# Two-layer GNN kernel: dense chunks prepared first in each step, the adjacency sum cleared in two parts, slot and offset tables computed later

## The chip, the core and the metric

The kernel runs on one core of one Trainium2 chip. The metric is the device time of one launch in microseconds (us). Engines are named as in the profile: PE is TensorE (PEld its weight loads), DVE is VectorE, ACT is ScalarE, POOL is GpSimd, SP is SyncE. Each engine has a queue of its own and works it strictly in order; engines wait for each other through semaphores.

## The reference

```python
edge_index = jnp.stack([src, dst])                 # 53125 edges, 3125 nodes, 256 features
h = jnp.maximum(_layernorm(x, axis=-1), 0.0)
x = x + _L0_gnn_ref(h, edge_index, edge_weight, ...)
h = jnp.maximum(_layernorm(x, axis=-1), 0.0)
x = x + _L1_gnn_ref(h, weight, gamma, beta, src, dst, edge_type_8)

# _L0_gnn_ref
score = X @ pool_p / norm(pool_p)
top_vals, perm = top_k(score, f)                   # 256 of 3125 rows, in order
X_tilde = X[perm] * tanh(top_vals)[:, None]
W = GRU cell(X_tilde, initial_weight)              # 256 x 256
deg = segment_sum(ew, col); dinv = rsqrt(deg)
out = segment_sum((dinv[row] * ew * dinv[col])[:, None] * (X @ W)[row], col)

# _L1_gnn_ref
all_h = einsum('ni,rio->nro', h, weight)           # 8 relations
agg = segment_sum(all_h[src, rel], dst)
out = batch norm of agg over the nodes, with gamma and beta
```

The edges are sorted by destination.

## The kernel before, in words

Work is divided into groups of four windows of 512 edges (26 groups). The first layer sums features over the edges before it multiplies by the new weight W: a `sum_window` on PE (L1479) multiplies gathered source rows by a one-hot matrix of the destinations, and DVE adds the result into `acc` (`add_sums`, L883). The rows come by indirect DMAs that POOL issues (L404), four for each window, into a ring of four window places. ACT sends POOL the indices of a window once PE is done with that place of the ring (`stage`, L516).

**Ranking stage (about 92 to 213 us).** The top 256 nodes are found by counting, for each tile of 125 nodes, how many scores are larger. DVE compares a tile with all scores (`compare_tile`, L891), PE counts (L1489), DVE ranks and makes one-hot rows (L914), PE picks the rows (L1497). Windows of groups 1 to 5 are summed in between. Before the first comparison DVE computes in the kernel before a block of small tables (L952 to L1001) on one partition: offsets for the windows (`off_i`), numbers of passes, bases, and `slot_i`, which says in which step of the dense stage a finished node tile may be handled. It ends with the signal `z_ready`.

**State stage (about 213 to 241 us).** PE computes the GRU gates from the picked rows, ACT the sigmoids and tanh, DVE the products (L1044 to L1055), which give `w_new`. Then DVE makes the inputs of the dense chunks (L1063 to L1083). Group 6 is summed in between, and DVE makes the one-hot matrices of group 7 (`hot`, L865 and L870).

**Dense stage (about 241 to 642 us).** It consists of four long stretches, which are a loop, and a short one. A long stretch has 12 steps, numbered 0 to 11, each with one `sum_window`. Beside them it handles one group of four windows (16 blocks of 128 edges) without gathers: for a chunk (one window, four blocks) DVE makes one-hot factors (`prepare`: three comparisons at L1114, then L1120 and L1123). PE multiplies them to a piece of the adjacency matrix (`build`, L1565, blocks 0 to 15). DVE adds each piece into `by_src` (`add_by_src`, L1134), an adjacency sum of 25 x 140 columns. Then PE multiplies the hidden rows by that sum (the product, L1588, 50 products over steps 8 to 11), and DVE adds the result into `acc` (L1167). ACT clears `by_src` for the next stretch (L573). The plan LONG lists which step prepares which chunk (0: c0, 2: c1, 4: c2, 5: c3) and which blocks a step builds; SHORT is the plan of the short stretch, with 8 steps.

Finished node tiles are handled in pairs of steps, where `slot_i` says so. In an even step ACT ends the tile before (`norm_relu`, L536), if there was one, and copies the new tile (`take_tile`, L526). In the odd step PE multiplies it by W (`times_w`, L1552), DVE adds and normalizes (`norm_stats`, L1090 to L1099), and ACT takes a root (L531). In the next even step DVE does `norm_scale` (L1103, L1105), for which `norm_relu` waits.

The waits that the prediction uses: `build` of block b needs the chunk prepared and the addition of block b-2 done, since two PSUM banks take turns. `add_by_src(b)` needs the build. `add_sums` of a step needs its `sum_window`. PE's order in a step is sum, `times_w`, builds, product pieces. DVE's order is `add_sums`, `hot`, `norm_scale` or `norm_stats`, additions, `prepare`.

After the short stretch the node tiles that are left (two in the profiled run) are handled one after the other, h goes out to `table2`, and the second layer runs (from about 665 us) with POOL's gathers and PE's products (L1626, L1639).

## Time and profile before

| | |
|---|---|
| median of 3 runs | 1247.52 us (1242.06 to 1248.81) |
| the profiled execution | 1241.8 us, span 1239.8 us |
| mean granted PE clock | 0.785 of full speed |
| busy over the span | PE 76%, PEld 70%, POOL 62%, DVE 53%, ACT 27% |
| chain that ended last, by engine | PE 34%, issue 18%, POOL 16%, DVE 16%, DMA 7% |

The first two rows are device times. The span goes from the first to the last instruction; 2.0 us of the execution lie outside it. The granted clock is the speed that PE was allowed, 1.00 being 2.4 GHz and 0.50 being 1.2 GHz. "Issue" in the chain is time in which an engine waited for nothing that the profile shows.

### The profile page before, as it was taken

What the parts mean: (1) busy time and instruction counts of PE and PEld (TensorE: products, weight loads), DVE (VectorE), ACT (ScalarE), POOL (GpSimd) and SP (SyncE); (2) the same over time, 40 slices, a digit from 0 to 9 for tenths busy, and PEclk for the clock granted to TensorE, in tenths of its full rate; (3) what the DMA queues carried; (4) which work ended last, traced back from release to release, by engine and by line L of the source; (5) the groups of instructions that cost most, each with busy time, mean ns of one, the idle gap of its engine ahead of it and who ended that gap; (6) DMA issues with size and microseconds to landing.
All of it is one profiled execution on the core that took longest, in us unless ns stands there. A gap on an engine that the chain in (4) does not pass through costs nothing.

```text
span 1239.8 us, 21246 instructions
## 1 busy us (share of the span) xinstructions
PE 937.0 (76%) x6113; PEld 872.3 (70%) x6114; DVE 655.8 (53%) x1680; ACT 329.7 (27%) x732; POOL 764.6 (62%) x776
## 2 busy tenths in 40 slices
PE   0657999688778779877772677778787878788775
PEld 0546999577768669766672677778787878788774
DVE  7837666564464662655612454545454555554544
ACT  4852354222423423213233011111111111111112
POOL 1274677764655646646305777777777777777760
PEclk9755578655757658557575999998989898988998
DMA  9352233332322323223104333333333333333323
GB/s 209 114 152 58 83 98 104 104 90 69 86 85 82 97 72 90 85 68 90 56 5 123 101 106 106 99 101 102 102 103 100 104 103 101 103 101 102 100 87 105
DMA packets 55433, 119.03 MB, mean 96 GB/s; under 512 B 14040, under 2 KB 30768, under 8 KB 55246
## 3 DMA queue, kind: packets, MB, share of 16 engines
q0 software_dynamic: 36096, 98.61, 27.6%
q1 hardware_dynamic: 18754, 18.88, 5.7%
q10 hardware_dynamic: 520, 0.85, 0.2%
q8 instruction: 22, 0.36, 0.1%
q14 instruction: 41, 0.33, 0.1%
HBM read 108.68 MB, written 9.61 MB: 95 GB/s over the span
## 4 chain that ended last, share of the span: by engine, by line
PE 34%; issue 18%; POOL 16%; DVE 16%; DMA 7%; DVEq 4%; ACT 2%; SPq 2%; POOLq 0%; ACTq 0%
POOL ring L404 16%; PE bank L1479 9%; PE bank L1626 7%; DMA ring<-table,idx_now 6%; PE bank L1588 6%; PE bank L1639 4%; DVE scr_b L1120 3%; PE bank L1497 3%; DVE scr_b L1123 2%; DVE gru_t L1134 2%; PE bank L1489 2%; PE bank L1565 2%; DVEq L299 1%; PE bank L1552 1%; DMA h<-_gnn_initial_weight_dram 1%
## 5 line engine op out<-in xcount | busy, mean ns | idle before, releaser
L404 POOL DMA_INDIRECT ring<-table,idx_now x752 | 747.8, 994 | 350.7 <-issue 214.4
L1626 PE MATMUL bank<-hots,ring 128*128 128x128 f32 x1664 | 233.2, 299 | 126.0 <-DMA ring<-table,idx_now 103.8
L1626 PEld LDWEIGHTS bank<-hots,ring 128*128 128x128 f32 x1664 | 217.2, 211 | 138.4 <-issue 69.3
L1287 DVE TENSOR_TENSOR scr_b<-scr_b,bank 128x256 f32 x416 | 175.5, 422 | 252.6 <-PE bank L1626 202.2
L1479 PEld LDWEIGHTS bank<-hots,ring 128*128 128x128 f32 x1344 | 235.5, 268 | 21.9 <-issue 17.6
L1479 PE MATMUL bank<-hots,ring 128*128 128x40 f32 x1344 | 231.8, 348 | 16.7 <-DMA ring<-table,idx_now 16.7
L1639 PE MATMUL bank<-scr_b,scr_a 128*128 128x140 f32 x1664 | 216.8, 287 | 1.5 <-DVE scr_b L1287 1.5
L1639 PEld LDWEIGHTS bank<-scr_b,scr_a 128*128 128x128 f32 x1664 | 210.1, 195 | 1.7 <-DVE scr_b L1287 1.7
L641 ACT ACTIVATE idx_now<-src_t 128x4 int32 (+1 forms) x104 | 21.6, 208 | 466.5 <-PE bank L1626 466.5
L1565 PE MATMUL bank<-scr_b 128*125 128x325 bf16 x240 | 76.7, 485 | 66.4 <-DVE gru_t L1134 33.7
L1565 PEld LDWEIGHTS bank<-scr_b 128*125 128x125 bf16 x240 | 47.7, 222 | 90.9 <-issue 43.2
L883 DVE TENSOR_TENSOR acc<-acc,bank 128x80 f32 x84 | 20.0, 238 | 153.0 <-PE bank L1479 130.0
L1247 DVE TENSOR_TENSOR hots<-iota,z_t 128x512 f32<-128x512 f32 x108 | 74.7, 694 | 13.6 <-DVE scr_b L1287 3.1
L1588 PE MATMUL bank<-gru_t,scr_a 125*128 125x140 f32 x500 | 71.4, 306 | 0.3 <-DVE gru_t L1134 0.3
L1588 PEld LDWEIGHTS bank<-gru_t,scr_a 125*128 125x128 f32 x500 | 69.3, 210 | 1.0 <-issue 0.4
L531 ACT ACT_TABLE_LOAD x25 | 32.1, 1283 | 136.0 <-DVE ln L1099 136.0
L1552 PE MATMUL bank<-w_new,scr_b 128*125 128x256 f32 x100 | 45.7, 603 | 29.6 <-ACT scr_b L526 29.6
L516 ACT ACTIVATE idx_now<-src_t 128x4 int32 (+1 forms) x84 | 17.4, 207 | 155.3 <-PE bank L1479 155.0
L1134 DVE TENSOR_TENSOR gru_t<-gru_t,bank 125x325 f32 x80 | 39.5, 494 | 34.5 <-issue 16.8
L634 ACT ACTIVATE scr_b<-iota 128x2240 f32<-128x2240 f32 x26 | 53.7, 2068 | 3.4 <-issue 3.3
L1552 PEld LDWEIGHTS bank<-w_new,scr_b 128*125 128x125 f32 x100 | 26.5, 294 | 35.1 <-ACT scr_b L526 31.1
L516 ACT ACT_TABLE_LOAD x27 | 34.6, 1283 | 51.5 <-PE bank L1479 51.5
(283 smaller groups left out, 769.2 us busy)
## 6 DMA issues: line engine op xcount, KB each, us to landing
ring<-table,idx_now POOLq DMA_INDIRECT x752, 2.7
table<-scr_a SPq DMA_DIRECT2D x5, 560.0 KB
table<-h_sb SPq DMA_DIRECT2D x25, 112.0 KB
out_dram<-x_sb SPq DMA_DIRECT2D x5, 448.0 KB
scr_a<-in_L_gnn_weight_dram SPq DMA_DIRECT2D x2, 1024.0 KB, 7.1
x_sb<-in_x_dram SPq DMA_DIRECT2D x1, 1568.0 KB
scr_b<-score_row SPq DMA_DIRECT2D x1, 1367.2 KB
x_sb<-in_x_dram SPq DMA_DIRECT2D x1, 1232.0 KB
```

Source lines behind the costliest of these rows:

```text
L404: pool.indirect_dma_start(ring[:, BPW * v + k, :], None, table, bass.IndirectOffsetOnAxis(ap=idx_now[:, v, k:k + 1], axis=0),).then_inc(ga ...
L516: act.activation(idx_now[:, v, :], src_t[:, :, ds(coming * WPI + v, 1)].rearrange("p k a -> p (k a)"), ACT.Copy).then_inc(idx_ready[0], 1)
L634: act.activation(z_sum[par], iota[:, 0:GW].unsqueeze(1).broadcast_to([P, H * NREL, GW]), ACT.Copy, scale=0.0).then_inc(z_cleared, 1)
L1134: dve.tensor_tensor(at, at, bank[6 + b % 2][0:T, 0:NT * ZD].rearrange("p (h w) -> p h w", h=NT), ALU.add).then_inc(d_added, 1)
L1247: dve.tensor_tensor(z_hot[:, v, :, :], iota[:, 0:NZ].unsqueeze(1).broadcast_to([P, BPW, NZ]), z_t[:, :, ds(i * WPI + v, 1)].broadcast_to([ ...
L1287: dve.tensor_tensor(at, at, bank[s // 2][:, 256 * (s % 2):256 * (s % 2) + 256].rearrange("p (m w) -> p m w", w=ZW), ALU.add).then_inc(z_ad ...
L1479: last = pe.matmul(win[v][:, h, :], ring[:, BPW * v + k, P * h:P * (h + 1)], onehot[:, v, k, :], start=(k == 0), stop=(k == BPW - 1))
L1552: last = pe.matmul(bank[4][0:T, 0:F], s_tile[:, h, :], w_new[:, h, :], start=(h == 0), stop=(h == H - 1))
L1565: last = pe.matmul(bank[6 + b % 2][0:T, 0:NT * ZD], lo_hot[c % 2][:, b, q, :], hi_hot[c % 2][:, b, :, :].rearrange("p h w -> p (h w)"), st ...
L1588: last = pe.matmul(bank[5][:, GW * h:GW * (h + 1)], hp[0:T, hi, P * h:P * (h + 1)], by_src[0:T, hi, :], start=(hi == 0), stop=(hi == NT - 1))
L1626: last = pe.matmul(bank[s // 2][:, 256 * (s % 2) + P * h:256 * (s % 2) + P * (h + 1)], ring[:, BPW * v + k, P * h:P * (h + 1)], z_hot[:, v ...
L1639: last = pe.matmul(bank[4 + h][:, 0:GW], wr[:, k, F * r + P * h:F * r + P * (h + 1)], z_sum[par][:, NREL * k + r, :], start=(r == 0 and k ...
```

## The change

Three things are changed.

1. In every step of the dense stage DVE runs `prepare` ahead of `add_sums`, `hot`, the normalization and the additions, where it ran it behind them. In LONG the chunks keep their steps. In SHORT chunk 1 stays in step 0, and chunks 2 and 3 are put in steps 2 and 3 in place of 1 and 2, which is the same place in DVE's queue as before.
2. ACT clears `by_src` in two parts (1820 and 1680 columns instead of 3500). The first follows a new signal `dense_half`, which PE gives once it has used the first 13 of the 25 parts for the last time; the second follows `d_product` as before.
3. The block of tables (L952 to L1001, up to `z_ready`) stands behind the one-hot matrices of group 7 in the state stage, ahead of the GRU products, instead of ahead of the first comparison.

```diff
-SHORT = dict(prep={0: [0, 1], 1: [2], 2: [3]},
+SHORT = dict(prep={0: [0, 1], 2: [2], 3: [3]},
...
+        d_half = sem("dense_half")
...
-            def clear_by_src():
-                act.activation(by_src, iota[:, 0:GW].unsqueeze(1).broadcast_to([P, NT, GW]), ACT.Copy,
+            def clear_by_src(a, b):
+                act.activation(by_src[:, a:b, :], iota[:, 0:GW].unsqueeze(1).broadcast_to([P, b - a, GW]), ACT.Copy,
                                scale=0.0).then_inc(d_cleared, 1)
...
+                    if q == len(coming) * WPI - 1:
+                        act.wait_ge(d_half, d + 1)
+                        act.sem_inc(gate_a, 1)
+                        clear_by_src(0, 13)
                 act.wait_ge(d_product, d + 1)
                 act.sem_inc(gate_a, 1)
-                clear_by_src()
+                clear_by_src(13, NT)
...
                     add_sums(i, v, base)
-            row = "p (i v) -> p i v"
...
-            dve.sem_inc(z_ready, 1)
             dve.wait_ge(scores_in, 32)
             for t in COMPARED_FIRST:
                 compare_tile(t)
...
                 dve.tensor_tensor(rz[:, m, :], bank[4 + m][:, :], gh[m][:, 0:2 * F], ALU.add).then_inc(rz_in, 1)
                 add_hot(GRU_IT, FIRST_IT, 2 + m, base)
+            row = "p (i v) -> p i v"
...
+            dve.sem_inc(z_ready, 1)
             for m in range(H):
                 dve.wait_ge(rz_ready, m + 1)
...
             def add_by_src(d, b, off):
                 n = d * 16 + b
                 if b == 0:
-                    dve.wait_ge(d_cleared, d + 1)
+                    dve.wait_ge(d_cleared, d * 2 + 2)
...
                     if v == 0:
                         base = load_bases(its[q // WPI])
+                    for c in plan["prep"].get(q, []):
+                        prepare(d * WPI + c, c)
                     if coming[q // WPI] is None:
                         add_sums(m, v, base)
...
                         add_by_src(d, b, off[b % BPW])
-                    for c in plan["prep"].get(q, []):
-                        prepare(d * WPI + c, c)
                 base, = dense_loader(dense_base[0:1, ds(dense_it, 1)])
...
                                          by_src[0:T, hi, :], start=(hi == 0), stop=(hi == NT - 1))
+                        if x == NT + 12:
+                            last.then_inc(d_half, 1)
```

DVE's queue around the GRU products, in the kernel before: the last one-hot matrix (`hots`) of group 7, and the GRU products directly behind it.

```order
L883 TENSOR_TENSOR acc<-acc,bank3 128x2x40
L865 TENSOR_TENSOR hots<-iota_w,rel_t 128x160
L870 TENSOR_TENSOR hots<-hots,ew_t 128x160
L1049 TENSOR_TENSOR scr_b<-scr_b,hots 128x256
L1050 TENSOR_TENSOR scr_b<-scr_b,bank6 128x256
```

The same place in the changed kernel, where the line numbers are its own.

```order
L889 TENSOR_TENSOR acc<-acc,bank3 128x2x40
L871 TENSOR_TENSOR hots<-iota_w,rel_t 128x160
L876 TENSOR_TENSOR hots<-hots,ew_t 128x160
L1001 TENSOR_TENSOR oh_rank<-block_row,group_f 1x104 x4
L1004 TENSOR_SCALAR off_i<-oh_rank 1x416
L1006 TENSOR_REDUCE z_flag<-oh_rank 1x1
```

The whole block, 38 rows that end with the second cast into `slot_i`, has moved there.

DVE's queue in a long stretch at the end of step 5, in the kernel before: `prepare` of chunk 3 ends (L1120, L1123), then comes `add_sums` of step 6, which reads bank2.

```order
L1117 REGISTER_ALU
L1118 ISA
L1120 ISA
L1120 TENSOR_TENSOR scr_b<-scr_b,ew_parts 128x1500
L1123 TENSOR_TENSOR scr_b<-scr_b 128x1300
L883 ISA
L883 TENSOR_TENSOR acc<-acc,bank2 128x2x40
```

The same place in the changed kernel: the additions of blocks 9 and 10 (L1140), then `add_sums` of step 6 (L889).

```order
L1140 TENSOR_TENSOR gru_t<-gru_t,bank7 125x25x13
L1138 REGISTER_ALU
L1140 ISA
L1140 TENSOR_TENSOR gru_t<-gru_t,bank6 125x25x13
L889 ISA
L889 TENSOR_TENSOR acc<-acc,bank2 128x2x40
```

`prepare` of chunk 3 no longer stands between the addition of block 10 and `add_sums` of step 6; it stands ahead of `add_sums` of step 5. PE's queue holds the same instructions in the same order in both kernels.

## Rows read from the trace of the kernel before

**Rows 1.** Timeline, DVE, 91 to 101 us (start us, us, engine line op, out<-in, count [idle before <-releaser]).

```profile
91.60 0.24 DVE L883 TENSOR_TENSOR acc<-acc,bank 128x80 f32 x1 [11.66 <-PE bank L1479]
91.88 0.89 DVE L952 TENSOR_TENSOR oh_rank<-block_row,group_f 1x104 f32<-1x104 f32 x4
...
99.53 0.17 DVE L1001 CAST slot_i<-slot_f 1x28 int32<-1x28 f32 x1
99.86 3.47 DVE L891 TENSOR_SCALAR_CACHE_REDUCE scr_b<-scr_b,score 125x3125 bf16<-125x3125 f32 x1 [0.16 <-DVE slot_i L1001]
```

**Rows 2.** Timeline, PE, from 97 us.

```profile
97.71 2.94 PE L1479 MATMUL bank<-hots,ring 128*128 128x40 f32 x16
108.42 2.69 PE L1489 MATMUL bank<-ones_b,scr_b 125*125 125x1 bf16 x24 [7.77 <-DVE gru_t L940]
```

**Rows 3.** Stretch 90 to 92 us; last come granted clock, DMA share, GB/s.

```profile
90.00:92.00 2.00, 2.00 (x8) 1.68 (x8) 0.36 (x2) 0.19 (x2) 1.39 (x3) 0.50 0.34 100
```

**Rows 4.** Timeline, DVE, state stage.

```profile
228.46 0.32 DVE L870 TENSOR_TENSOR hots<-hots,ew_t 128x160 f32<-128x160 f32 x1
228.70 0.42 DVE L1049 TENSOR_TENSOR scr_b<-scr_b,hots 128x256 f32<-128x256 f32 x1
...
241.07 0.24 DVE L883 TENSOR_TENSOR acc<-acc,bank 128x80 f32 x1 [2.70 <-issue]
```

**Rows 5.** Timeline, DVE, third long stretch.

```profile
411.25 0.24 DVE L883 TENSOR_TENSOR acc<-acc,bank 128x80 f32 x1 [3.98 <-issue]
...
413.19 0.21 DVE L1105 TENSOR_SCALAR ln<-ln 125x1 f32<-125x1 f32 x1
...
416.27 1.51 DVE L1123 TENSOR_TENSOR scr_b<-scr_b 128x1300 bf16<-128x1300 bf16 x1
...
419.47 0.48 DVE L1090 SCALAR_TENSOR_TENSOR x_sb<-bank,dinv,x_sb 125x256 f32 x1
...
437.62 0.24 DVE L883 TENSOR_TENSOR acc<-acc,bank 128x80 f32 x1 [0.77 <-PE bank L1479]
...
450.29 0.50 DVE L1134 TENSOR_TENSOR gru_t<-gru_t,bank 125x325 f32 x1 [0.77 <-issue]
...
452.68 0.68 DVE L1114 TENSOR_TENSOR scr_b<-iota_b,src_lo 128x500 bf16<-128x500 bf16 x1
...
457.39 0.24 DVE L883 TENSOR_TENSOR acc<-acc,bank 128x80 f32 x1 [0.24 <-DVE scr_b L1123]
...
459.90 0.49 DVE L1134 TENSOR_TENSOR gru_t<-gru_t,bank 125x325 f32 x1 [0.37 <-issue]
```

**Rows 6.** Timeline, PE, third long stretch.

```profile
414.68 2.07 PE L1552 MATMUL bank<-w_new,scr_b 128*125 128x256 f32 x4 [4.50 <-ACT scr_b L526]
417.91 1.89 PE L1565 MATMUL bank<-scr_b 128*125 128x325 bf16 x6 [1.16 <-DVE scr_b L1123]
...
450.85 1.07 PE L1565 MATMUL bank<-scr_b 128*125 128x325 bf16 x3 [2.86 <-DVE gru_t L1134]
451.71 3.47 PE L1479 MATMUL bank<-hots,ring 128*128 128x40 f32 x16
...
460.45 1.07 PE L1565 MATMUL bank<-scr_b 128*125 128x325 bf16 x3 [2.10 <-DVE gru_t L1134]
```

**Rows 7.** Timeline, ACT, third long stretch.

```profile
413.62 0.60 ACT L536 ACTIVATE h_sb<-x_sb,ln  x1
```

**Rows 8.** Timeline, PE, second long stretch, step 8.

```profile
385.17 1.90 PE L1479 MATMUL bank<-hots,ring 128*128 128x40 f32 x16
```

**Rows 9.** Timeline, DVE, start of the short stretch.

```profile
574.58 0.24 DVE L883 TENSOR_TENSOR acc<-acc,bank 128x80 f32 x1 [1.27 <-PE bank L1479]
```

**Rows 10.** Timeline, ACT, end of the short stretch.

```profile
641.96 1.28 ACT L573 ACT_TABLE_LOAD   x1 [3.90 <-PE bank L1588]
643.25 3.12 ACT L573 ACTIVATE gru_t<-iota 128x3500 f32<-128x3500 f32 x1
...
647.68 0.41 ACT L526 ACTIVATE scr_b<-acc 128x250 f32 x1
```

More of the change, by code:

```diff
@@ L597, in stretch @@
                             count_tile()
+                    if q == len(coming) * WPI - 1:
+                        act.wait_ge(d_half, d + 1)
+                        act.sem_inc(gate_a, 1)
+                        clear_by_src(0, 13)
                 act.wait_ge(d_product, d + 1)
                 act.sem_inc(gate_a, 1)
-                clear_by_src()
+                clear_by_src(13, NT)
             act.wait_ge(w_ready, 2)
             act.wait_ge(gates_ready, 4)
-            clear_by_src()
+            clear_by_src(0, 13)
+            clear_by_src(13, NT)
             act.wait_ge(rank_used, NT)
@@ L949, in _, with add_hot @@
                     add_sums(i, v, base)
+            dve.wait_ge(scores_in, 32)
+            for t in COMPARED_FIRST:
+                compare_tile(t)
+            keep_old_gates(1)
+            dve.wait_ge(tanh_ready, 1)
+            before = COMPARED_FIRST
+            for i in range(START, GRU_IT):
+                base = load_bases(i)
+                for v in range(WPI):
+                    add_sums(i, v, base)
+                    at = (i - START) * WPI + v
+                    tiles = COMPARED[at] if at < len(COMPARED) else []
+                    if tiles:
+                        compare_tile(tiles[0])
+                    for t in before:
+                        if t < NT - 1:
+                            add_counts(t)
+                    for t in tiles[1:]:
+                        compare_tile(t)
+                    before = tiles
+                    if at in RANKED:
+                        rank_tiles(*RANKED[at])
+                    for t in HOT_RANKS.get(at, []):
+                        hot_rank(t)
+            dve.wait_ge(rank_used, NT)
+            dve.tensor_copy(xt[:, 0, :], bank[6][:, 0:F]).then_inc(xt_kept, 1)
+            dve.tensor_copy(xt[:, 1, :], bank[7][:, 0:F]).then_inc(xt_kept, 1)
+            dve.sem_inc(hot_step, GRU_IT * WPI)
+            dve.sem_inc(hot_ready[0], GRU_IT * WPI)
+            base = load_bases(GRU_IT)
+            def add_hot(m, coming, v, base):
+                add_sums(m, v, base)
+                hot(m + 1, coming, v)
+            dve.wait_ge(gh_kept, 2)
+            add_hot(GRU_IT, FIRST_IT, 0, base)
+            add_hot(GRU_IT, FIRST_IT, 1, base)
+            for m in range(H):
+                dve.wait_ge(gates_ready, 2 * m + 1)
+                dve.tensor_tensor(rz[:, m, :], bank[4 + m][:, :], gh[m][:, 0:2 * F], ALU.add).then_inc(rz_in, 1)
+                add_hot(GRU_IT, FIRST_IT, 2 + m, base)
             row = "p (i v) -> p i v"
@@ L1002, in _ @@
             dve.sem_inc(z_ready, 1)
-            dve.wait_ge(scores_in, 32)
-            for t in COMPARED_FIRST:
-                compare_tile(t)
-            keep_old_gates(1)
-            dve.wait_ge(tanh_ready, 1)
-            before = COMPARED_FIRST
-            for i in range(START, GRU_IT):
-                base = load_bases(i)
-                for v in range(WPI):
-                    add_sums(i, v, base)
-                    at = (i - START) * WPI + v
-                    tiles = COMPARED[at] if at < len(COMPARED) else []
-                    if tiles:
-                        compare_tile(tiles[0])
-                    for t in before:
-                        if t < NT - 1:
-                            add_counts(t)
-                    for t in tiles[1:]:
-                        compare_tile(t)
-                    before = tiles
-                    if at in RANKED:
-                        rank_tiles(*RANKED[at])
-                    for t in HOT_RANKS.get(at, []):
-                        hot_rank(t)
-            dve.wait_ge(rank_used, NT)
-            dve.tensor_copy(xt[:, 0, :], bank[6][:, 0:F]).then_inc(xt_kept, 1)
-            dve.tensor_copy(xt[:, 1, :], bank[7][:, 0:F]).then_inc(xt_kept, 1)
-            dve.sem_inc(hot_step, GRU_IT * WPI)
-            dve.sem_inc(hot_ready[0], GRU_IT * WPI)
-            base = load_bases(GRU_IT)
-            def add_hot(m, coming, v, base):
-                add_sums(m, v, base)
-                hot(m + 1, coming, v)
-            dve.wait_ge(gh_kept, 2)
-            add_hot(GRU_IT, FIRST_IT, 0, base)
-            add_hot(GRU_IT, FIRST_IT, 1, base)
-            for m in range(H):
-                dve.wait_ge(gates_ready, 2 * m + 1)
-                dve.tensor_tensor(rz[:, m, :], bank[4 + m][:, :], gh[m][:, 0:2 * F], ALU.add).then_inc(rz_in, 1)
-                add_hot(GRU_IT, FIRST_IT, 2 + m, base)
             for m in range(H):
```

## The prediction

> **What bounds the kernel now.** I read the chain of waits first. It names PE for 34% and DVE and POOL for 16% each, so no engine bounds the whole and each stage is read by itself in the timelines. Three places matter.
>
> At the start of the ranking stage DVE is the bound. It ends the last addition of group 0 at 91.84 us and then works on the tables from 91.88 until the first comparison at 99.86 [rows 1]. PE ends a window at 100.65 and idles 7.77 us for DVE, until 108.42 [rows 2]. The DMAs carry 100 GB/s from 90 us on [rows 3], which is about the stream of gathers alone, and the comparison shows no wait for a DMA; so the scores lay ready at 91.9.
>
> In the state stage DVE writes the last one-hot matrix from 228.46 and starts the GRU products (L1049) at 228.70, with no gap between [rows 4]. From there until `add_sums` of the first stretch at 241.07 it has one short "issue" gap and waits for no engine.
>
> In a long stretch (the third stands for all; its start S is 411.25) DVE is nearly full until the addition of block 11 at 459.90. It waits once for PE, 0.77 us at 437.62, of which 0.3 is there at every such place [rows 5]. PE waits for DVE several times in that part: 1.16, 2.86 and 2.10 us [rows 6]. From build 13 at 460.45 PE is the bound, with sums, builds and the product until the end of the stretch. So what sets a stretch is when DVE has added block 11, after which build 13 follows at once.
>
> **Tables moved (part 3).** In front the whole 7.98 us (91.88 to 99.86) leave DVE's path. PE's window ends at 100.65 all the same. From the first comparison to PE's start DVE needs 108.42 - 99.86 = 8.6 us [rows 1, 2], so PE could start at 91.9 + 8.6 = 100.5, and its idle of 7.77 us shrinks to about 0.1: a gain of 7.7. Behind it the ranking stage shifts as a whole; POOL's gathers follow PE's windows. In the state stage the block stands where DVE has no idle time [rows 4], so 8.0 us come back, and PE and ACT wait for `z_ready` and `w_new` meanwhile; POOL, which asks for `z_ready` only behind all gathers of the layer, ends the gathers at hand and then waits for ACT. Net +0.3 us. The bounds: -7.7 if something else than DVE set the start of the dense stage, +8.0 if the front gain is not realised. I take +0.3, since both rows show DVE without a wait.
>
> **`prepare` first in the long stretches (part 1).** No instruction is added; DVE's load in a stretch is the same. What changes is what a wait is covered by. PE's order in steps 5 and 6 is builds 8, 9, 10, then the sum of step 6, then builds 11, 12, 13. Build 10 needs block 8 added. In the kernel before the addition of block 8 starts at 450.29, build 10 at 450.85, the sum of step 6 at 451.71 and ends at about 455.0; DVE meanwhile prepares chunk 3 from 452.68 and finds the sum long ready at 457.39 [rows 5, 6]. That `prepare` is the cover. Now it runs before block 8 is added: it costs 457.39 - 452.68 = 4.7 us with its gap, and the wait at 437.62 falls away (0.5). Block 8 starts at 450.29 + 4.7 - 0.5 = 454.5 and is done at 455.0; build 10 takes 0.86 (450.85 to 451.71), so it ends at 455.9; the sum takes 3.3, so 459.2; from `add_sums` of step 6 to the addition of block 11 it is 459.90 - 457.39 = 2.5, so 461.8 instead of 459.90. That is +1.9 us for a stretch, and DVE idles about 2.5 us at step 6. The bounds: if the sum ran at full clock (1.7 instead of 3.3) it would be +0.3; if nothing fell away at 437.62, +2.4.
>
> A second wait appears where a tile of the stretch before is still open. At the start of the third stretch `norm_scale` ends at 413.40, ACT's `norm_relu` starts at 413.62, and PE's `times_w` at 414.68, 1.3 us behind `norm_scale` [rows 5 to 7]. `norm_scale` now stands behind `prepare` of chunk 0, 4.8 us later, at 418.2. Then `times_w` runs from 419.4 to 421.5, and `norm_stats` of step 1, which waits for it and stood at 419.47, comes 2.0 us later; everything on DVE behind it too. Queued on PE behind `times_w` are builds 0 and 1: 421.5 instead of 417.91. The trace shows this open tile at the start of stretches 2 and 3; stretch 1 has no tile before it, and stretch 4 follows a stretch without a tile in its last step. The bounds are 0 (if DVE had slack later) and 2.0 for each; since DVE is full, I take 2.0. In steps 3 and 5 `norm_scale` is late as well, but DVE has the additions of the step (and in step 5 a `prepare`) between it and `norm_stats`; with 1.3 us to `times_w` and 2.1 for it, this comes out at the time when DVE gets there, so I cost it at nothing.
>
> Sum for the long stretches: 4 x 1.9 + 2 x 2.0 = +11.6 us, with bounds of 4 x 0.3 = +1.2 and 4 x 2.4 + 4 x 2.0 = +17.6.
>
> **Short stretch.** DVE waits 1.27 us for a window at its start [rows 9]; `prepare` fills that. Later chunks keep their place in the queue. -1.2 us (bounds -1.3 and 0).
>
> **Clearing in two parts (part 2).** In the long stretches ACT's clearing ends earlier in some, but the first addition of a stretch stands 8 us behind it on DVE, and where ACT has an open tile it now waits for `norm_scale`: 0. At the end of the short stretch it is on the path: table load at 641.96, 3.12 us of clearing from 643.25, then another load and the next tile at 647.68 [rows 10]. With the first load and 1820 of 3500 columns done under the product, up to 1.28 + 1.62 = 2.9 us go. What is late next are the branches by which ACT and DVE pass over the block for further passes; a similar jump leaves DVE idle 3.98 us at 411.25 [rows 5]. Bounds -2.9 and 0; I take -1.5, the middle.
>
> **Sum.** +0.3 + 11.6 - 1.2 - 1.5 = +9.2 us. The profiled execution took 1241.8 us, so it would be 1251.0; the median is 5.7 above that execution, so from the median 1256.7. That execution is as fast as the fastest run shown, so the true level before is likely a little under the median; I say 1255. About 0.5% (6 us) is what a measurement of this kernel can tell from no change.
>
> **A rule on the clock.** A sum of 16 matmuls takes 3.47 us at half clock in the third stretch [rows 6] and 1.90 us at full clock in step 8 of the second, behind a `times_w` and two builds without a gap [rows 8]. The change puts `times_w` and the builds of steps 3 and 5 back to back as well. The Trainium skill, "TensorE: Matmul & The Clock Gate", Part 1, says that the throttled state is the default and that activity releases it. By that rule the clock could rise earlier, which is the third rival below; by the rows of steps 5 and 6 a wait of over 5 us would still stand between build 9 and build 10, ahead of the sums that count.
>
> **The rivals.**
> 1. *It hides.* The idle time at step 6 and the wait for `times_w` are taken up by slack that I have not seen, so that the stretches cost no more than their lower bound of +1.2. Then 1247.5 + 0.3 + 1.2 - 1.2 - 1.5 = 1246. For it: DVE's load is unchanged. Against it: 459.90 leads straight to 460.45 in [rows 5, 6].
> 2. *The table block hides (faster).* If the start of the dense stage were set by gathers or PE, the front gain of 7.7 would stay. With rival 1 for the stretches: 1246 - 8.0 = 1238. It decides where the block costs DVE less than 4 us at its new place. Against it: [rows 4].
> 3. *The clock rises earlier (faster).* If in each long stretch the sums of steps 6, 7 and 8 ran at full clock, 3 x 1.6 = 4.8 us would go four times: 1255 - 19 = 1236.
> 4. *Every stretch waits more.* A tile is open at all four starts, and `times_w` of steps 3 and 5 holds DVE too: the upper bound of +17.6 instead of +11.6, and nothing from the clearing: 1255 + 6.0 + 1.5 = 1262.5.
>
> **How the numbers follow.** The forecast has 0.50, rival 1 0.25, rivals 2 and 3 together 0.14, rival 4 0.11. The forecast's own range is 1249 to 1261; 3 points of its 50 lie under the bound of +0.5%, as 0.25 of rival 1 do. Faster 0.14, same 0.28, slower 0.58. The range reaches into rivals 1 and 4: 1244 to 1264.
>
> **What would show it.** In the trace of the changed kernel: the first comparison at about 92 us, PE's idle before 101 us gone, and the dense stage beginning on DVE at the same time as before, about 241 us, within 1 us. In each long stretch an idle of DVE of 2 to 3 us before `add_sums` of step 6, waiting for PE; in stretches 2 and 3 an idle of 2 us before `norm_stats` of step 1. The distance from S to the addition of block 11 is 48.65 us now and would be 50.5 (52.5 in stretches 2 and 3). The forecast falls if that distance stays under 49.5, if the sum of step 6 takes 1.9 us, or if DVE begins the dense stage several us earlier than before.

## The result and the profile after

| | before | changed |
|---|---|---|
| median | 1244.79 us (1241.06 to 1248.81, 4 runs) | 1257.11 us (1255.78 to 1261.17, 4 runs) |
| the profiled execution | 1241.8 us, span 1239.8 us | 1256.69 us, span 1254.9 us |
| mean granted PE clock | 0.785 | 0.794 |

The ratio is 1.0104, 95% interval 1.0059 to 1.0149: the change costs 12.9 us (7.3 to 18.5). A second set of 12 runs gave 1.0106 (1.0066 to 1.0147). The forecast was 1255 us and slower.

The page of the changed kernel: the work is the same, and the shares of the chain hardly differ. The page alone does not say where 15 us went.

```profile
span 1254.9 us, 21254 instructions
PE 923.0 (74%) x6113; PEld 863.7 (69%) x6114; DVE 655.9 (52%) x1680; ACT 329.5 (26%) x738; POOL 769.7 (61%) x776
...
PE 37%; issue 17%; POOL 17%; DVE 14%; DMA 7%; DVEq 3%; ACT 3%; SPq 2%; POOLq 0%; ACTq 0%
```

Line numbers of the changed kernel are one higher than before up to L574 and six higher from L871 on (up to the table block). The two traces are compared below by place. The marks are the last `add_sums` of group 0, the last cast ahead of the dense stage (into `ew_parts`), and the DVE addition that ends each stretch (L1167 before, L1173 after).

| part of the span | before | changed | difference |
|---|---|---|---|
| up to the last addition of group 0 | 91.60 | 89.83 | -1.8 |
| from there to the last cast of the dense inputs | 146.54 | 149.83 | +3.3 |
| stretch 1 | 85.08 | 87.41 | +2.3 |
| stretch 2 | 83.60 | 92.02 | +8.4 |
| stretch 3 | 83.39 | 88.26 | +4.9 |
| stretch 4 | 82.66 | 85.66 | +3.0 |
| short stretch | 69.48 | 67.59 | -1.9 |
| from there to the end | 597.45 | 594.30 | -3.2 |

The sum is +15.1 us, the difference of the spans. The first row lies ahead of everything that was changed, so its -1.8 us belongs to the execution and not to the change.

**Front.** DVE's timeline of the changed kernel (start us, us, engine line op, out<-in, count [idle before <-releaser]):

```profile
89.83 0.24 DVE L889 TENSOR_TENSOR acc<-acc,bank 128x80 f32 x1 [10.19 <-PE bank L1485]
90.10 3.47 DVE L897 TENSOR_SCALAR_CACHE_REDUCE scr_b<-scr_b,score 125x3125 bf16<-125x3125 f32 x1
...
98.44 0.69 DVE L945 COPY gru_t<-bank 128x512 f32<-128x512 f32 x1 [0.94 <-PE bank L1449]
```

and PE's:

```profile
89.42 3.76 PE L1444 MATMUL bank<-gru_t 128*128 128x512 f32 x4
93.11 2.07 PE L1445 MATMUL bank<-brow,ones 1*128 1x512 f32 x2
...
98.27 3.64 PE L1485 MATMUL bank<-hots,ring 128*128 128x40 f32 x16
101.70 2.48 PE L1495 MATMUL bank<-ones_b,scr_b 125*125 125x1 bf16 x22
```

The first comparison follows the last addition directly, where [rows 1] had the tables between them, and the idle time of 7.77 us ahead of the counts [rows 2] is gone. But from the last addition to the counts it is 11.87 us against 16.82 before (101.70 - 89.83 and 108.42 - 91.60): 4.9 us are gained, not 7.7, because PE's own work is now the later of the two. Its matmuls of the old gates and the window behind them all run at half clock here (2.07 us at 93.11, 3.64 us at 98.27). In [rows 2] the window took 2.94 us, at a clock that had risen.

**State stage.** DVE's timeline of the changed kernel:

```profile
221.79 0.32 DVE L876 TENSOR_TENSOR hots<-hots,ew_t 128x160 f32<-128x160 f32 x1
222.03 0.93 DVE L1001 TENSOR_TENSOR oh_rank<-block_row,group_f 1x104 f32<-1x104 f32 x4
...
230.44 0.43 DVE L1055 TENSOR_TENSOR scr_b<-scr_b,hots 128x256 f32<-128x256 f32 x1 [0.22 <-DVE slot_i L1050]
...
242.38 0.68 DVE L1120 TENSOR_TENSOR scr_b<-iota_b,src_lo 128x500 bf16<-128x500 bf16 x1 [2.48 <-issue]
```

The block stands in the open for 8.4 us (222.03 to 230.44), which [rows 4] gave reason to expect. The dense stage begins at 242.38, 1.3 us later than in [rows 4], and 3.1 us later when both are counted from the last addition of group 0.

**Third long stretch.** DVE's timeline of the changed kernel:

```profile
419.09 0.45 DVE L1173 TENSOR_TENSOR acc<-acc,bank 128x280 f32 x1 [0.80 <-PE bank L1594]
423.32 0.68 DVE L1120 TENSOR_TENSOR scr_b<-iota_b,src_lo 128x500 bf16<-128x500 bf16 x1 [3.78 <-issue]
...
433.86 0.48 DVE L1096 SCALAR_TENSOR_TENSOR x_sb<-bank,dinv,x_sb 125x256 f32 x1 [2.29 <-PE bank L1558]
...
469.33 0.50 DVE L1140 TENSOR_TENSOR gru_t<-gru_t,bank 125x325 f32 x1 [0.79 <-issue]
...
474.43 0.24 DVE L889 TENSOR_TENSOR acc<-acc,bank 128x80 f32 x1 [2.85 <-PE bank L1485]
...
476.93 0.49 DVE L1140 TENSOR_TENSOR gru_t<-gru_t,bank 125x325 f32 x1 [0.37 <-issue]
```

and PE's:

```profile
449.29 2.34 PE L1485 MATMUL bank<-hots,ring 128*128 128x40 f32 x16
...
452.32 1.87 PE L1485 MATMUL bank<-hots,ring 128*128 128x40 f32 x16
...
469.88 1.08 PE L1571 MATMUL bank<-scr_b 128*125 128x325 bf16 x3 [5.81 <-DVE gru_t L1140]
470.75 3.47 PE L1485 MATMUL bank<-hots,ring 128*128 128x40 f32 x16
```

Both waits that were forecast are there: 2.29 us ahead of `norm_stats` of step 1 (`times_w` is late), and 2.85 us ahead of `add_sums` of step 6, where [rows 5] had 0.24. They are the same in the second stretch; in the first and fourth only the one at step 6 is of that size. On PE the wait ahead of build 10 has grown from 2.86 [rows 6] to 5.81 us, and the sum of step 6 behind it is again at half clock.

### The profile page after: what moved, and what is told of

Its sections match the earlier page's. It is cut to its first block, busy times and chain, and to the rows that moved or that the text cites. A ratio compares the mean times of both kernels' runs of the same rounds, so it can differ in the third digit from the quotient of the medians.

```text
span 1254.9 us, 21254 instructions
## 1 busy us (share of the span) xinstructions
PE 923.0 (74%) x6113; PEld 863.7 (69%) x6114; DVE 655.9 (52%) x1680; ACT 329.5 (26%) x738; POOL 769.7 (61%) x776
## 4 chain that ended last, share of the span: by engine, by line
PE 37%; issue 17%; POOL 17%; DVE 14%; DMA 7%; DVEq 3%; ACT 3%; SPq 2%; POOLq 0%; ACTq 0%
POOL ring L405 17%; PE bank L1485 10%; PE bank L1634 7%; PE bank L1594 6%; DMA ring<-table,idx_now 5%; PE bank L1647 4%; DVE scr_b L1126 3%; PE bank L1503 3%; DVE scr_b L1129 2%; PE bank L1558 2%; PE bank L1571 2%; PE bank L1495 2%; DVE gru_t L1140 1%; DVEq L300 1%; DMA h<-_gnn_initial_weight_dram 1%
## 5 line engine op out<-in xcount | busy, mean ns | idle before, releaser
L1634 PE MATMUL bank<-hots,ring 128*128 128x128 f32 x1664 | 235.9, 302 | 122.7 <-DMA ring<-table,idx_now 104.4
L1634 PEld LDWEIGHTS bank<-hots,ring 128*128 128x128 f32 x1664 | 219.9, 213 | 134.4 <-issue 89.7
L1485 PEld LDWEIGHTS bank<-hots,ring 128*128 128x128 f32 x1344 | 221.9, 255 | 28.0 <-issue 25.9
L1485 PE MATMUL bank<-hots,ring 128*128 128x40 f32 x1344 | 218.7, 336 | 22.9 <-DMA ring<-table,idx_now 11.8
L1571 PE MATMUL bank<-scr_b 128*125 128x325 bf16 x240 | 70.1, 452 | 55.7 <-DVE gru_t L1140 48.4
L889 DVE TENSOR_TENSOR acc<-acc,bank 128x80 f32 x84 | 20.0, 238 | 151.7 <-PE bank L1485 142.8
L1571 PEld LDWEIGHTS bank<-scr_b 128*125 128x125 bf16 x240 | 46.1, 209 | 74.0 <-DVE gru_t L1140 55.9
L1140 DVE TENSOR_TENSOR gru_t<-gru_t,bank 125x325 f32 x80 | 39.5, 494 | 33.8 <-issue 16.8
```

What stands on the lines that cost most here:

```text
L1140: dve.tensor_tensor(at, at, bank[6 + b % 2][0:T, 0:NT * ZD].rearrange("p (h w) -> p h w", h=NT), ALU.add).then_inc(d_added, 1)
L1485: last = pe.matmul(win[v][:, h, :], ring[:, BPW * v + k, P * h:P * (h + 1)], onehot[:, v, k, :], start=(k == 0), stop=(k == BPW - 1))
L1571: last = pe.matmul(bank[6 + b % 2][0:T, 0:NT * ZD], lo_hot[c % 2][:, b, q, :], hi_hot[c % 2][:, b, :, :].rearrange("p h w -> p (h w)"), st ...
L1634: last = pe.matmul(bank[s // 2][:, 256 * (s % 2) + P * h:256 * (s % 2) + P * (h + 1)], ring[:, BPW * v + k, P * h:P * (h + 1)], z_hot[:, v ...
```

## The experiments

Each was timed against the kernel before on the same chip. Differences in us are the ratio times the median of the kernel before in that call (1243.8, 1244.7 and 1243.5 us). Beside the times I use one distance that is read from each trace: from the end of the stretch before (L1167; for stretch 1 from the last cast to `ew_parts`) to the start of the addition of block 11. It holds all that DVE does while it is the bound. The rest, from block 11 to the end of the stretch, is PE's; below it is called the tail.

| distance to block 11, stretches 1 to 4 | us |
|---|---|
| before, first profile | 51.5, 53.8, 53.1, 53.1 |
| before, second profile | 51.5, 53.9, 53.2, 53.1 |
| changed, first profile | 54.1, 58.5, 57.8, 55.6 |
| changed, second profile | 54.1, 58.6, 58.1, 55.7 |
| tables late alone | 51.8, 54.1, 53.5, 53.6 |
| `prepare` first alone | 54.5, 59.1, 58.3, 55.9 |
| the same, chunk 3 late | 51.8, 56.2, 56.0, 53.4 |
| the same, chunk 0 late | 54.2, 56.7, 55.9, 55.7 |

| block 11 to the end, stretches 1 to 4 | us |
|---|---|
| before, both profiles | 33.6 and 33.7, 29.8, 30.3, 29.6 |
| changed, both profiles | 33.4 and 33.3, 33.5, 30.4 and 30.3, 30.1 and 30.0 |
| `prepare` first alone | 29.8, 31.5, 29.9, 29.7 |
| tables late alone | 29.8, 31.5, 30.5, 29.4 |
| clearing in two parts alone | 29.8, 31.5, 30.8, 29.9 |
| chunk 3 late | 33.5, 29.8, 31.0, 29.8 |
| chunk 0 late | 33.5, 29.8, 30.8, 30.2 |

The first table repeats within 0.3 us between two profiles of one kernel. The kernel with the tables late alone, whose dense stage is the program of before, lies 0.1 to 0.5 us above it in each stretch, 1.5 us in sum. Differences larger than that can be read from single profiles. The second table needs more care, as will be seen.

**The three parts, one at a time**

*Part 1 alone, `prepare` first*, with the plan SHORT as in the change.

```diff
+                    for c in plan["prep"].get(q, []):
+                        prepare(d * WPI + c, c)
                     if coming[q // WPI] is None:
...
-                    for c in plan["prep"].get(q, []):
-                        prepare(d * WPI + c, c)
```

> The kernel before with part 1 alone: prepare first in every step (LONG and SHORT), the table block and the clearing as before. Theory A, the terms on record: 4 x 1.9 + 2 x 2.0 - 1.2 = +10.4 us. Theory B, read from the trace of the changed kernel (its long stretches are 18.8 us longer in sum, 8.4 of them in the second, the short one is 1.9 shorter): +16.9 us. If the long stretches are longer only because the table block and the clearing shifted something, it comes out under +6. In the trace: an idle of DVE of 2.5 to 3 us before add_sums of step 6 in every long stretch. If the half clock in step 8 of the second stretch belongs to part 1, the sum there takes 3.47 us and not 1.90.

Measured: ratio 1.0154 (1.0123 to 1.0185), +19 us (15 to 23). The distances to block 11 grow by 3.0, 5.2, 5.2 and 2.8 us, in sum 16.2. The recorded +10.4 lies under the interval, +16.9 in it. No other part alone shows a loss that is clear of the noise, so part 1 is what costs the time. In the second stretch `add_sums` of step 6 waits on DVE, and PE's sum of step 8 runs at full clock:

```profile
378.80 0.24 DVE L883 TENSOR_TENSOR acc<-acc,bank 128x80 f32 x1 [2.85 <-PE bank L1479]
389.12 1.88 PE L1479 MATMUL bank<-hots,ring 128*128 128x40 f32 x16
```

So the half clock in step 8, which the changed kernel shows, did not come with part 1 alone in this profile.

*Part 3 alone, the table block in the state stage.* The block of L952 to L1001 and its signal are cut out ahead of the first comparison and put in front of the GRU products.

> The kernel before with part 3 alone: the table block in the state stage. Theory A, on record: 7.7 us gained in front, 8.0 lost behind, +0.3 us. Theory B, from the trace of the changed kernel: only 4.9 gained in front, since PE's old gates and its next window run at half clock there, and 8.4 lost behind, about +3.1 us. In the trace the two differ in PE's old gates after the last window of group 0: part of them at full clock (B false) or all at half clock (B right).

Measured: 1.0014 (0.9991 to 1.0036), +1.7 us (-1.1 to +4.5). The interval holds both values. The trace has all of PE's old gates at half clock, and 11.88 us from the last addition to the counts, as in the changed kernel. Behind the counts single profiles do not settle the rest. From the last addition of group 0 to the last cast this profile takes 155.0 us, and the two of the changed kernel, with the same program in that part, take 149.8 and 146.6 us. The kernel before takes 146.5 and 148.2 us in its two profiles. In the ranking stage the same sum of 16 matmuls takes 3.47 us in this profile (from 145.72 us) and 1.88 in the first one of the changed kernel (from 146.73).

*Part 2 alone, the clearing in two parts.*

```diff
-                clear_by_src()
+                clear_by_src(13, NT)
```

with the first part and its signal as in the change.

> The kernel before with part 2 alone: the clearing in two parts. Theory A, on record: -1.5 us (bounds -2.9 and 0), all at the end of the short stretch. Theory B, from the trace of the changed kernel: -2.6 us at that place. The long stretches are to keep their lengths in both. Rival: in the long stretches times_w of step 1 also comes earlier, and they get shorter, in sum -4 us or more.

Measured: 0.9986 (0.9958 to 1.0015), -1.7 us (-5.2 to +1.9), which does not tell the theories apart. The trace does. ACT at the end of its short stretch:

```profile
635.30 1.28 ACT L574 ACT_TABLE_LOAD   x1 [1.04 <-PE bank L1594]
636.60 3.21 ACT L574 ACTIVATE gru_t<-iota 128x1820 f32<-128x1820 f32 x2
639.97 1.28 ACT L527 ACT_TABLE_LOAD   x1 [0.16 <-issue]
641.26 0.41 ACT L527 ACTIVATE scr_b<-acc 128x250 f32 x1
```

The stretch ends on DVE at 638.55, so the load and the first part lie under the product. The tile copy starts 2.71 us behind that end; in [rows 10] it starts 5.33 us behind the end of the stretch, which was at 642.35. That is -2.6 us. The distances to block 11 are those of the kernel before (51.5, 53.9, 53.1, 53.0), so the rival that the long stretches get shorter is out.

**The two terms of part 1**

*Chunk 3 late.* Taken from the kernel with `prepare` first alone; only the chunk of step 5 goes back to the end of its step.

```diff
-LONG = dict(prep={0: [0], 2: [1], 4: [2], 5: [3]},
+LONG = dict(prep={0: [0], 2: [1], 4: [2]}, late={5: [3]},
```

> As the run with prepare first alone, but chunk 3 of the long stretches is prepared at the end of step 5, where the kernel before has it; the other three chunks come first in their steps. Theory A (the cover of the sum of step 6 is what is lost, 1.9 us in each long stretch): 4 x 1.9 = 7.6 us better than with all chunks first, so about +2.8 against the kernel before by the terms on record. Rival C (the wait before norm_stats of step 1 and its like in steps 3 and 5 are the main loss): within 2 us of the run with all chunks first. In the trace DVE should not wait for PE before add_sums of step 6.

Measured: 1.0057 (1.0038 to 1.0076), +7.1 us (4.7 to 9.5), 12 us better than with all chunks first. Block 11 is back by 2.6, 2.9, 2.3 and 2.5 us, in sum 10.4: this is the larger term, and rival C is out. DVE in the third stretch of this kernel:

```profile
454.82 0.68 DVE L1115 TENSOR_TENSOR scr_b<-iota_b,src_lo 128x500 bf16<-128x500 bf16 x1
...
459.52 0.24 DVE L884 TENSOR_TENSOR acc<-acc,bank 128x80 f32 x1 [0.24 <-DVE scr_b L1124]
```

With `prepare` behind the additions the sum of step 6 runs under it, and `add_sums` waits for nothing.

*Chunk 0 late.* The same with `late={0: [0]}` and chunks 1 to 3 first.

> As the run with prepare first alone, but chunk 0 of the long stretches is prepared at the end of step 0, where the kernel before has it, behind norm_scale; chunks 1, 2 and 3 come first in their steps. Theory A (the second term on record: norm_scale behind prepare of chunk 0 makes times_w and norm_stats of step 1 late by 2.0 us in stretches 2 and 3): 4 us better than with all chunks first. From the trace of that run (stretches 2 and 3 longer by 2.4 and 1.6 us than their neighbours): the same 4. Rival: the wait for times_w was taken up elsewhere, no difference. The wait for PE before add_sums of step 6 is to stay, since chunk 3 stays first.

Measured: 1.0089 (1.0062 to 1.0116), +11.1 us (7.7 to 14.4), 8 us better than with all chunks first. Block 11 is back by 0.3, 2.4, 2.4 and 0.2 us: only in stretches 2 and 3, as forecast, and by 2.4 where 2.0 stood. The loss left by the distances is 10.9 us in sum. Its DVE timeline of the third stretch shows how the other term is made up:

```profile
441.95 0.68 DVE L1115 TENSOR_TENSOR scr_b<-iota_b,src_lo 128x500 bf16<-128x500 bf16 x1 [0.72 <-DVE gru_t L1135]
...
459.02 0.49 DVE L1135 TENSOR_TENSOR gru_t<-gru_t,bank 125x325 f32 x1 [0.78 <-issue]
...
464.12 0.24 DVE L884 TENSOR_TENSOR acc<-acc,bank 128x80 f32 x1 [2.85 <-PE bank L1482]
...
466.63 0.49 DVE L1135 TENSOR_TENSOR gru_t<-gru_t,bank 125x325 f32 x1 [0.38 <-issue]
```

Its time, 8 us better in another set of runs, lies 4 us above the recorded 4, but each of the two intervals is 7 to 8 us wide. By its trace the stretch before ends at 410.74, so block 8 is added 48.28 us behind it. Before, it was 450.29 [rows 5] less 406.82, the end of stretch 2, = 43.47: +4.8, where I had 4.7 - 0.5 = 4.2. From block 8 to block 11 it is 7.6 us against 9.6. Together +2.8. The 0.5 us that were to fall away did not: at the start of step 4 stand 0.72 us of idle time which wait for no other engine, where [rows 5] has 0.77 us ahead of 437.62.

**Whose is the slow tail of the second stretch?**

In the changed kernel PE's part of stretch 2 is 3.7 us longer than before. The trace shows it as clock. PE in steps 8 and 9 of the second stretch:

```profile
393.77 3.48 PE L1485 MATMUL bank<-hots,ring 128*128 128x40 f32 x16
397.04 5.75 PE L1594 MATMUL bank<-gru_t,scr_a 125*128 125x140 f32 x24
```

where [rows 8] has 1.90 us for that sum, and the first product piece takes 3.12 us. Two kernels were run once more for it.

*The kernel before, a second profile.*

> The kernel before once more, for its profile alone. In the trace shown before, PE's clock rose at 94.9 us, in step 9 of the first stretch and by step 6 of the second. If these places belong to the program, they come again. If they differ from one execution to the next, the first product pieces and the sum of step 8 take another time here (3.1 against 5.8 us, 1.9 against 3.5 us) in at least one stretch, and single stretches differ by up to 4 us while the waits up to the sum of step 7 are the same.

It took 1245.97 us. In front PE's clock does not rise this time:

```profile
94.82 2.07 PE L1439 MATMUL bank<-brow,ones 1*128 1x512 f32 x2
...
99.97 3.63 PE L1479 MATMUL bank<-hots,ring 128*128 128x40 f32 x16
```

In the long stretches it rises at the same places as in the first profile: the sum of step 8 in the second stretch takes 1.89 us and the first product piece 3.12, and no stretch differs by more than 0.2 us from the first profile. What differs lies outside the dense stage: 1.6 us between the last addition of group 0 and the last cast, and 2.4 us behind the short stretch (599.9 against 597.5 us). So not all of the -3.2 us in the last row of the comparison above can be put down to the clearing.

*The changed kernel, timed and profiled again.*

> The changed kernel once more, timed and with a profile. If the half clock in steps 7 and 8 of the second stretch (product's first piece 5.75 us, 33.5 us from the addition of block 11 to the end of the stretch against 29.8 in the kernel before) belongs to the change, it comes again. If it differs from one execution to the next, as between the two profiles of the kernel before in the front, it may be 29.8 or 31.5 here, while the distances from the start of a stretch to the addition of block 11 stay at 54.1, 58.5, 57.8 and 55.6 us. Ratio: the single edits add up to +19 us (+1.5%), the first measurement said +1.04%.

Measured: 1.0106 (1.0066 to 1.0147), +13.2 us (8.2 to 18.3). The profile shows the opposite in front, a clock that rises:

```profile
93.08 1.12 PE L1445 MATMUL bank<-brow,ones 1*128 1x512 f32 x2
...
95.81 1.98 PE L1485 MATMUL bank<-hots,ring 128*128 128x40 f32 x16
99.13 2.11 PE L1495 MATMUL bank<-ones_b,scr_b 125*125 125x1 bf16 x20 [1.34 <-issue]
```

The counts now start 8.8 us behind the last addition (90.30), not 11.9: the full front gain of 8.0 us. So the gain up to the counts is 4.9 or 8.0 us, by a clock that is no property of the kernel. The second stretch comes out slow again:

```profile
391.04 3.48 PE L1485 MATMUL bank<-hots,ring 128*128 128x40 f32 x16
394.32 5.73 PE L1594 MATMUL bank<-gru_t,scr_a 125*128 125x140 f32 x24
```

The second table above puts this in order. The tail of the first stretch is 29.8 or 33.3 to 33.7 us, and this goes across the kernels: tables late alone has there the very program of before, and is fast where both profiles of before are slow. Where the first tail is fast, the second is 31.5 us, with `prepare` first or without. Where the first is slow, the second is 29.8 us in both profiles of before, with chunk 3 late and with chunk 0 late, and 33.5 us in both of the changed kernel. So the 3.7 us are no accident of one profile. What brings them is argued and not shown: in these profiles they come where a slow first tail meets a second stretch whose block 11 is 4.7 us late. The one profile with `prepare` first alone has a fast first tail, so no run shows whether part 1 without the other two would bring them. How many executions are of that sort stays open too, since only profiled ones show it. The Trainium skill, "TensorE: Matmul & The Clock Gate", Part 1, says that the point of the rise varies between runs of the same kernel; the trace agrees, with 3.0 us between two profiles of one kernel in front (11.87 and 8.83 us to the counts).

**Where the work would go better**

*The table block in an idle time that is there anyway.* [Rows 1] show DVE waiting 11.66 us ahead of the last addition of group 0.

```diff
                 for v in range(WPI):
+                    if v == WPI - 1:
+                        tables()
                     add_sums(i, v, base)
```

> The kernel before with the table block ahead of the last addition of group 0, where DVE idles 11.66 us for PE, which waits for a gather. Nothing is added behind. Theory B (the front was worth 4.9 us when PE runs at half clock there and the state stage was what took it back): -5 us, or -7.7 where PE's clock rises there. Rival: DVE or PE is not what sets the start of the dense stage, and less than 2 us are gained. The block in the idle time should not lengthen it: the last addition stands at the same time as before.

Measured: 0.9939 (0.9906 to 0.9972), -7.6 us (-11.7 to -3.5). DVE of this kernel:

```profile
80.61 0.89 DVE L949 TENSOR_TENSOR oh_rank<-block_row,group_f 1x104 f32<-1x104 f32 x4
...
88.73 0.17 DVE L998 CAST slot_i<-slot_f 1x28 int32<-1x28 f32 x1
92.46 0.24 DVE L883 TENSOR_TENSOR acc<-acc,bank 128x80 f32 x1 [3.56 <-PE bank L1483]
92.73 3.47 DVE L891 TENSOR_SCALAR_CACHE_REDUCE scr_b<-scr_b,score 125x3125 bf16<-125x3125 f32 x1
```

The block still leaves 3.56 us of the wait. The counts start at 104.41, 11.95 us behind the last addition. The rival is out, and the interval holds both -5 and -7.7. The front gain is real; in the change it is paid back in the state stage.

*With the clearing in two parts as well.*

> The kernel before with the table block ahead of the last addition of group 0 and the clearing in two parts; nothing else. The medians of the single edits add up to -7.6 and -1.7, so -9.3 us. Rival: the clearing is worth nothing, -7.6; or the trace of the single edit is right, in which the part behind the short stretch is some 3 to 4 us shorter, -11.

Measured: 0.9931 (0.9896 to 0.9965), -8.6 us (-12.9 to -4.4). The interval holds all three recorded values. In the trace the tile copy starts 2.71 us behind the end of the short stretch, as with the clearing in two parts alone.

*Two chunks one stretch ahead*, on the kernel before.

```diff
-LONG = dict(prep={0: [0], 2: [1], 4: [2], 5: [3]},
+LONG = dict(prep={2: [2], 4: [3]}, ahead={8: [0], 9: [1]},
...
-SHORT = dict(prep={0: [0, 1], 1: [2], 2: [3]},
+SHORT = dict(prep={1: [2], 2: [3]}, ahead={},
...
+                    for c in plan["ahead"].get(q, []):
+                        prepare(d * WPI + (WPI + c), c)
...
+            for c in range(2):
+                prepare(c, c)
```

> The kernel before, and chunks 0 and 1 of each stretch are prepared in steps 8 and 9 of the stretch before (for the first stretch ahead of it), where DVE idles while PE runs the product; chunk 2 is prepared in step 2 and chunk 3 in step 4. Theory A (DVE's load up to the addition of block 11 sets a long stretch): two prepares of 4.7 us leave that part in stretches 2 to 4, 9.4 us each as long as PE does not become the bound, and up to as much in the short one; at least -20 us, at most -38. Rival (the product and the gathers set the stretch, DVE has slack): under -6 us, with longer waits of PE for DMA. Third: PE becomes the bound after some 4 us in each stretch, in sum -12 to -16.

Measured: 0.9933 (0.9900 to 0.9966), -8.3 us (-12.4 to -4.2), far under the 20 of theory A. Block 11 comes 48.9, 49.0 and 48.0 us into stretches 2 to 4, so 4 to 5 us earlier and not 9.4. With less `prepare`, DVE waits for PE again (2.85 us ahead of `add_sums` of step 6). And from the start of the product to the end it is 26.0 us in stretches 1 and 2, against 22.2 and 19.4 before. The recorded -12 to -16 of the third reading overlaps the interval only at its edge.

*Chunk 0 alone ahead*, in step 7, with the tables in the gap and the clearing in two parts. The plan differs from that kernel's as follows; the short stretch loses its chunk 0, too.

```diff
-LONG = dict(prep={0: [0], 2: [1], 4: [2], 5: [3]},
+LONG = dict(prep={0: [1], 2: [2], 4: [3]}, ahead={7: [0]},
```

> As the run with the tables in the gap and the clearing in two parts, and only chunk 0 is prepared one stretch ahead, in step 7; chunk 1 in step 0, chunk 2 in step 2, chunk 3 in step 4. If DVE's load up to the addition of block 11 sets the stretch, 4.7 us go from stretches 2 to 4 and up to as much from the short one: -9.3 - 4 x 4.7 = -28 us at most; if PE becomes the bound after 2 to 4 us in each, -17 to -23. Rival: step 7 delays the additions of the last blocks or the sum of step 8 and gives the gain back, -10.

Measured: 0.9917 (0.9879 to 0.9955), -10 us (-15 to -6), hardly more than the -8.6 us without it: the rival's number. The product part is 26.4 us in stretches 1 and 2. PE and ACT in steps 8 and 9 of the second stretch show the second term of part 1 (a late `norm_scale`) at another place, first ACT's `norm_relu`, which waits for `norm_scale`:

```profile
391.27 0.60 ACT L537 ACTIVATE h_sb<-x_sb,ln  x1 [6.34 <-DVE ln L1115]
391.87 0.41 ACT L527 ACTIVATE scr_b<-acc 128x250 f32 x1
```

then PE:

```profile
392.34 2.07 PE L1565 MATMUL bank<-w_new,scr_b 128*125 128x256 f32 x4 [3.89 <-ACT scr_b L527]
394.20 5.31 PE L1601 MATMUL bank<-gru_t,scr_a 125*128 125x140 f32 x26
```

`prepare` in step 7 makes `norm_scale` of step 8 late, `times_w` of step 9 waits 3.89 us for the tile, and behind that wait the product is back at half clock: 5.31 us for 26 matmuls that take 3.26 us elsewhere. The rival had named the last additions or the sum of step 8 as what would be delayed. In this stretch neither was: block 15 is added at 382.99, ahead of that `prepare` (383.61), and the sum of step 8 had started at 381.35. It was the normalization.

*Both chunks ahead, in steps 7 and 9*, with the tables in the gap and the clearing in two parts.

> As the run with the tables in the gap and the clearing in two parts, and chunks 0 and 1 are prepared one stretch ahead, in steps 7 and 9 (not 8 and 9). From the medians: -7.6 - 1.7 - 8.3 = -17.6 us. If the placement in step 8 was what made the product part of stretches 1 and 2 longer (26.0 us from the product's start to its end against 19.4 to 22.1), up to 8 us more are gained, -25. Rival: the prepare in step 9 alone makes times_w of step 11 late, and it stays at -18.

Measured: 1225.36 us median (1217.58 to 1230.97, 6 runs) against 1243.54, ratio 0.9831 (0.9787 to 0.9875), -21 us (-26 to -15). The interval holds -18 as well as -25, so the time doesn't tell the recorded values apart. The product part of stretches 1 and 2 is still 26.3 and 25.1 us, so the placement in step 8 was not its cause alone; what else makes it longer stays open. By the trace the gain of the dense stage lies in the later stretches: against the kernel before, stretches 1 and 2 are 5.6 and 2.3 us longer, stretches 3 and 4 are 4.2 and 5.1 us shorter, and the short one is 9.3 us shorter. This is the fastest kernel of the case: 1.7% faster than the kernel before and, by the ratios of the two, 2.7% faster than the changed one.

## Why the prediction came out as it did

The time was in the range and the sign was right, but 1255 us against 1257.1 looks better than the sum behind it. The forecast of the difference was +9.2 us; measured are +12.9 and +13.2, against a kernel before whose median of four runs is 1244.8 us. I had set its level at 1245.8 (1255 - 9.2), 1.0 us too high, and that hides a third of the shortfall; this is luck, and no sign of a good sum. The mechanism of part 1 was right and its size too small. Rival 1 (it hides) is out: the long stretches cost 14.7 us, not 1.2. Term by term:

- *Front gain, -7.7: right only with a clock that rises.* I subtracted from PE's end of window at 100.65 as if it were fixed. It came from one profile, in which the clock had risen. Elsewhere PE's window is the later one, and 4.9 us are left. The block at its new place costs 8.4 us, not 8.0. With 4.9 or 8.0 us gained that makes net +0.4 or +3.5 instead of +0.3; timed alone it is +1.7 (-1.1 to +4.5). The clock in the ranking stage behind the counts moves single profiles by more than this. Rival 2 (the block hides) is out.
- *The cover of the sum of step 6, 4 x 1.9: right in mechanism, too small.* It is 2.3 to 2.9 us in a stretch, 10.4 in sum. The step that failed is the 0.5 us that should have fallen away at 437.62. That idle time is put down to PE, but nearly all of it stays (0.72 us) when no other engine is waited for; I had set its floor at 0.3. The upper bound of 4 x 2.4 already left these 0.5 us out. It was exceeded because the way from block 8 to block 11 takes 7.6 us, where my sum has 461.8 - 454.5 = 7.3: from the start of the sum of step 6 to `add_sums` it is 3.7 us in the changed kernel (470.75 to 474.43), not 3.3.
- *`times_w` of step 1, 2 x 2.0: right.* It is 2.4 us in stretches 2 and 3, and 0.2 to 0.3 in the others. In the changed kernel all four distances together grow by 14.5 us in the first profile and 14.9 in the second (14.7 in the mean), against 11.6. So both terms stand, at a size between the forecast and rival 4.
- *Nothing behind block 11.* I had no term for PE's part, and gave no reason for putting it at nothing. In both profiles it is the 3.7 us of the second stretch.
- *Short stretch, -1.2: a little too large.* Both chunks start 1.9 us earlier behind the end of stretch 4, but `add_sums` of step 1 only 0.4 us earlier, since `add_sums` of step 0 now stands behind them with a gap of its own. Block 11 comes 38.8 and 38.9 us behind the end of stretch 4, against 39.7 in both profiles of before: 0.9 us are gained. The rest of the 1.9 us of the first comparison is PE's part again, since the second profile has 69.25 us for the whole stretch, against 69.48.
- *Clearing, -1.5: too small.* It is -2.6 by the trace; timed alone it is -1.7 (-5.2 to +1.9). The branches that I expected to be late next cost 0.16 us on ACT.
- *The clock, rival 3: out, though half of its mechanism came.* In the third stretch `times_w`, builds and sums stand close, and the sums of steps 4 and 5 come to full clock (2.34 and 1.87 us). Behind the wait of 5.81 us ahead of build 10 the sum of step 6 takes 3.47 us again, as the paragraph on the clock had it.
- *The signs that I named.* First comparison directly behind group 0, no idle ahead of the counts, 2 to 3 us at step 6, 2 us at step 1: all seen. The dense stage began 1.3 us later, outside the 1 us. The distance from S to block 11 in the third stretch was to be 52.5 us and is 476.93 - 423.32 = 53.6.

With the measured sizes, 14.7 for the long stretches, 0.4 to 3.5 for the tables, -0.9 for the short stretch and -2.6 for the clearing make +12 to +15 us, which holds both measurements. The 3.7 us of PE's part in stretch 2 are not in this sum. With them it is +15 to +18, above both measurements and inside their intervals (up to 18.5 and 18.3); how many of the timed runs have them is not known. One more thing stays unexplained: the parts alone add up to +19 us (19, 1.7 and -1.7), the whole to 13. By the distances part 1 alone costs 16.2 us and the whole 14.7; these 1.5 us are no more than what two profiles of the same dense stage differ by. The intervals, 6 to 11 us wide, would allow that the whole gap of 6 us is nothing.

## What to carry to other kernels

Work that waits for nothing can be worth most where it stands, if another engine's operation runs under it. Before moving it forward, look for the wait behind it that shows almost no idle time (0.24 us here), because that one can become visible (2.85 us here).

A block that is taken off one busy stretch and put into another gains little (+1.7 us here, inside the noise). Put into an idle time of the same queue it gains (-7.6 us here). So list the longest waits of the engine first (11.66 us here).

When single profiles are compared, read the distance between two events that one engine bounds, rather than whole stretches.

## What the runs showed of the hardware

PE can work for long at half clock. In the changed kernel it is busy from 89.42 us to the counts at 101.70 without a gap, at a granted clock of 0.50 (1.2 GHz) all the time. In the second profile of the same kernel the granted clock from 93.08 to 99.10 us is 1.00 (2.4 GHz), and from 99.13 to 104.00, behind 1.34 us of idle time, it is 0.52. One profile's clock at a place is not a duration to calculate with.

In the long stretches the clock of one stretch goes with that of the one before: the tail of the second (29.8, 31.5 or 33.5 us) goes with that of the first (29.8 or 33.3 to 33.7 us) in the way shown above. Behind a slow first tail the second is 3.7 us longer in both profiles in which its block 11 is 4.7 us late. Why is not shown.
